# Base rows stored straight to the output, expert blocks adding to them by accumulating scatters

### Which function is being tuned?

```python
x = x + ga * attention(layernorm(x) * (1 + ca) + sa)
h = layernorm(x) * (1 + cb) + sb
shared  = (silu(h @ sg) * (h @ su)) @ sd
ids     = argmax(h @ gate_w)
xs      = h * sigmoid(max(h @ gate_w))
# rows of xs sorted by expert; e is the expert of a group of rows
routed  = (silu(xs @ rg[e]) * (xs @ ru[e])) @ rd[e]
out     = x + gb * (shared + routed)
```

### What was edited?

Sorted rows lose their base part: 258 words instead of 386, in the array in device memory, its blank rows, and the buffers they are loaded into. Each batch's base goes straight to the output with one plain DMA (`keep_base`), issued by SyncE for six batches and by ScalarE for the last two. The scatter of a batch into sorted order no longer waits for the shared expert. A block's result is multiplied by the gate alone, and GpSimd's scatter to the output adds it to what is there; GpSimd waits for all base stores ahead of the first of these. The pipeline's steps after batch 7 are replaced on every engine by a written-out order, `drain`, in which the position sort on VectorE and its small products on TensorE come before the last parts of the shared expert (the diff shows VectorE's `drain`). Of the matmuls that only keep TensorE busy there, 4 are left of 13.

```diff
-AWAKE_BEFORE_LAST, AWAKE_AFTER_LAST = 2, 11
+AWAKE_AFTER_LAST = 4
...
+S_XS, S_NUM, S_GATE = 0, C_NUM - C_XS, C_GATE - C_XS
+SORTED = ROW - C_XS
+
+LATE = 2
...
-        sorted_rows = nc.dram_tensor("sorted_rows", ((E + 1) * CAP, ROW), F32).ap()
+        sorted_rows = nc.dram_tensor("sorted_rows", ((E + 1) * CAP, SORTED), F32).ap()
...
-        rows_in = carve(RING, ROW)
+        rows_in = carve(RING, SORTED)
...
+        def keep_base(engine, b):
+            bk, before = product_of("down", b)
+            engine.wait_ge(q_out[bk], before + 1)
+            engine.dma_start(out_tok[:, b.k], tok[:, b.k, :, C_BASE:C_BASE + D]).then_inc(base_kept[b.k >= NB - LATE], 16)
...
+            sp.wait_ge(base_kept[0], 16 * (NB - LATE))
             sp.wait_ge(scattered, 16 * TILES * NB)
...
             def scatter(b, j):
...
                     pool.wait_ge(t_out[bk], before + 1)
                     pool.wait_ge(pos_done, b.k + 1)
-                    bk, before = product_of("down", b)
-                    pool.wait_ge(q_out[bk], before + 1)
...
-                    in_=tok[:, b.k, j], in_offset=None).then_inc(scattered, 16)
+                    in_=tok[:, b.k, j, C_XS:], in_offset=None).then_inc(scattered, 16)
...
             batches(step)
+            drain()
+            for n, batches_kept in enumerate((NB - LATE, LATE)):
+                pool.wait_ge(base_kept[n], 16 * batches_kept)
...
-                        in_=rows_out[:, r], in_offset=None, bounds_check=TOKENS - 1, oob_is_err=False).then_inc(unsorted[r], 16)
+                        in_=rows_out[:, r], in_offset=None, bounds_check=TOKENS - 1, oob_is_err=False,
+                        compute_op=ALU.add).then_inc(unsorted[r], 16)
...
+            def drain():
+                last = At(LAST)
...
+                choose(last)
+                shared_act(last + -1, 1)
+                score_of(last)
+                ranks_out(last)
+                shared_act(last + -1, 2)
+                shared_act(last + -1, 3)
+                sort()
+                shared_out(last + -1)
+                shared_act(last, 0)
+                shared_act(last, 1)
+                tables_out()
+                shared_act(last, 2)
+                shared_act(last, 3)
+                shared_out(last)
...
-                    V.tensor_tensor(rows_out[:, o.k % 4], RD[o.k % 2][:, 0:D], row[:, C_GATE:C_GATE + D], ALU.mult
-                                    ).then_inc(c_mul, 1)
-                    dve.wait_ge(c_mul, o.count(1, 1))
-                    V.tensor_tensor(rows_out[:, o.k % 4], rows_out[:, o.k % 4], row[:, C_BASE:C_BASE + D], ALU.add
+                    V.tensor_tensor(rows_out[:, o.k % 4], RD[o.k % 2][:, 0:D], row[:, S_GATE:S_GATE + D], ALU.mult
                                     ).then_inc(c_dout, 1)
```

### What did one profiled run look like?

One profiled execution on the slowest core, in us unless ns is written; L12 is line 12 of the kernel. 1 busy time (PEld: TensorE's weight loads), 2 busy tenths in 40 slices (PEclk: granted clock), 3 DMA queues, 4 the chain that ended last, 5 costly groups with the idle time before them and its releaser, 6 DMA issues.

```text
span 273.2 us, 5275 instructions
## 1 busy us (share of the span) xinstructions
PE 247.1 (90%) x1540; PEld 193.8 (71%) x1540; DVE 192.9 (71%) x674; ACT 111.5 (41%) x315; POOL 125.3 (46%) x147
## 2 busy tenths in 40 slices
PE   1689999999999999999999879998999999999940
PEld 1425586869779688797788867545999998776730
DVE  2633679899999999998888895662666655755540
ACT  2025545454372464534727142104444444455520
POOL 1331436341323735825444176350466655775570
PEclk9997999999999999999999997999999999999995
DMA  6999999999000110101139033237888899410000
GB/s 158 300 341 349 321 323 348 345 290 294 3 2 1 60 59 29 61 29 59 60 114 310 2 117 136 99 115 251 254 259 276 264 365 315 132 34 9 10 9 4
DMA packets 32535, 44.44 MB, mean 163 GB/s; under 512 B 4140, under 2 KB 27704, under 8 KB 32248
## 3 DMA queue, kind: packets, MB, share of 16 engines
q1 hardware_dynamic: 28920, 35.65, 42.9%
q0 software_dynamic: 3584, 8.42, 8.6%
HBM read 29.14 MB, written 19.11 MB: 177 GB/s over the span
## 4 chain that ended last, share of the span: by engine, by line
PE 60%; DMA 11%; issue 9%; DVE 9%; POOL 6%; ACT 2%; SPq 0%; POOLq 0%; DVEq 0%
PE bank L651 12%; PE bank L740 8%; DMA out<-tok 7%; PE bank L694 7%; PE bank L672 6%; PE bank L752 5%; POOL out L589 4%; PE bank L681 3%; PE bank L875 3%; PE bank L870 2%; PE bank L899 2%; PE bank L712 2%; PE bank L658 2%; PE bank L616 2%; DMA w_gu<-in_L_wmod 1%
## 5 line engine op out<-in xcount | busy, mean ns | idle before, releaser
L589 POOL DMA_INDIRECT out<-tok x48 | 47.4, 987 | 35.9 <-issue 18.5
L543 POOL TENSOR_TENSOR arena<-arena 128x512 f32<-128x512 f32 x16 | 20.3, 1268 | 45.9 <-issue 36.4
L556 POOL DMA_INDIRECT sorted_rows<-tok,pos_all x32 | 32.0, 1001 | 13.9 <-issue 7.3
L651 PE MATMUL bank<-arena,w_qk 128*128 128x512 f32 x64 | 35.6, 666 | 1.1 <-ACT arena L944 0.9
L740 PE MATMUL bank<-ht,w_sgu 128*128 128x256 f32 x128 | 33.3, 386 | 1.6 <-DVE sh_act_t L1249 0.9
L1381 DVE TENSOR_TENSOR tok<-tok,bank 128x256 f32<-128x256 f32 x48 | 20.1, 420 | 20.0 <-ACT tok L1071 14.6
L870 PE MATMUL bank<-tok,w_gu 128*128 128x128 f32 x256 | 33.9, 275 | 0.0
L899 PEld LDWEIGHTS bank<-arena,tok 128*128 128x128 f32 x192 | 26.4, 191 | 10.0 <-issue 9.0
L870 PEld LDWEIGHTS bank<-tok,w_gu 128*128 128x128 f32 x256 | 31.1, 192 | 0.2 <-issue 0.2
L899 PE MATMUL bank<-arena,tok 128*128 128x128 f32 (+1 forms) x192 | 29.5, 276 | 1.6 <-ACT tok L1076 1.1
L1071 ACT ACTIVATE tok<-bank 128x256 f32<-128x256 f32 x48 | 18.5, 385 | 26.5 <-PE bank L870 17.0
(11 more groups left out here) (137 smaller groups left out, 462.3 us busy)
## 6 DMA issues: line engine op xcount, KB each, us to landing
tok<-sorted_rows SPq DMA_DIRECT2D x48, 192.5 KB, 4.1
sorted_rows<-w_gu SPq DMA_DIRECT2D x1, 6352.5 KB, 24.2
w_gu<-in_L_ffn_routed_gate_w SPq DMA_DIRECT2D x4, 1024.0 KB, 13.1
w_gu<-in_L_ffn_routed_up_w SPq DMA_DIRECT2D x4, 1024.0 KB, 12.1
sorted_rows<-sorted_rows SPq DMA_DIRECT2D x16, 192.5 KB
tok<-in_L_attn_x SPq DMA_DIRECT2D x8, 256.0 KB, 5.3
out<-tok POOLq DMA_INDIRECT x48
tab<-in_table SPq DMA_DIRECT2D x1, 528.5 KB, 4.7
```

What stands on the lines that cost most here:

```text
L543: nc.gpsimd.tensor_tensor(qkt[:, b.k % 2, m], rope_parts[:, 2 * m], rope_parts[:, 2 * m + 1], ALU.add).then_inc(rot_done, 1)
L556: nc.gpsimd.indirect_dma_start(out=sorted_rows, out_offset=bass.IndirectOffsetOnAxis(ap=pos_all[:, b.k, j:j + 1], axis=0), in_=tok[:, b.k, ...
L589: nc.gpsimd.indirect_dma_start(out=out_rows, out_offset=bass.IndirectOffsetOnAxis(ap=rows_in[:, o.k % RING, C_NUM:C_NUM + 1].bitcast(I32), ...
L651: nc.tensor.matmul(to[:, :], w_qk[:, n], ht[:, b.k % 2], start=True, stop=True).then_inc(full, 1)
```

### What were the times without the change?

| | |
|---|---|
| median of 3 runs | 275.33 us (274.1 to 276.01) |
| profiled execution | 274.98 us, its span 273.2 us |
| busy: TensorE, VectorE, ScalarE, GpSimd | 90%, 71%, 41%, 46% |
| mean granted TensorE clock | 0.975 |
| last four scatters of sorted rows issued from | 178.27 us |
| first of 48 scatters to the output | 193.53 us |
| last of them | 265.32 us |
| hardware DMA queue / software DMA queue | 35.65 MB / 8.42 MB |

### What was predicted before the run?

The prediction took the chain of waits through the last batch's shared expert to bound the hand-over, and output buffers to matter only where they bind: 275.3 - 7 + 1, about 269 us, between 262 and 280.

### Faster or slower?

Slower: a run takes 8.7% more time than it did.

The changed kernel took 299.36 us (median of four runs, 297.5 to 302.8) against 274.89 us for the kernel before in the same session: a ratio of 1.087, 95% interval 1.081 to 1.093. The kernel is slower by 23.5 us. The profiled execution has a span of 295.6 us, 22.4 us over the 273.2 us of before.

The account below looks back on a forecast made before the run.

Parts of the forecast that it names:

- the cost of accumulation: Scatters to the output: each reads before it writes, so lands later; taken to cancel against sorted rows a third shorter.
- The hand-over from the last batch to the expert blocks: After the last batch: scatters into sorted order start 6.2 us earlier, positions perhaps another 1 us; 7 us off the end.
- The block stage's buffers: Block stage, four output buffers: VectorE waited 9.1 us before; later landings and freer DMA engines cancel, so no net change.
- the way to the other side: Block stage: landing takes some 10 us, some 20 blocks lose over 1 us each, near 292 us; slower by over 1% 0.22.
- The tail: End of the kernel: the last scatter to the output lands later, adding 1 us.
- the expected gain: Whole kernel: from 275.3 to about 269 us; faster by over 1% given 0.65.

### Why was the prediction wrong?

The forecast was 269 us, between 262 and 280; the kernel went from 274.9 to 299.4 us. Two terms of its sum failed, and the larger was missing altogether.

**The main cause: GpSimd needs 1.56 us to make an accumulating scatter, where a plain one takes 0.98.** The forecast took the cost of accumulation to be a later landing and nothing else, and set it off against shorter rows. It gave GpSimd the same time for each scatter as before. But GpSimd makes the 48 scatters to the output one after another, with 0.30 us between two: at 0.98 us it can issue one every 1.28 us and has to wait for blocks; at 1.56 us it can issue one every 1.86 us and the blocks wait for it. The stretch from the first to the last scatter grew from 71.8 to 87.5 us, 15.7 of the 22.4 us that the span gained. With plain scatters in place of accumulating ones (which leaves out the addition of the base), all else as changed, a scatter took 0.98 us again, the stretch 70.5 us, and the kernel 283.1 us. No row before gave the price of accumulating, but how little room there was could be read: GpSimd's timeline showed 0.98 us for a scatter and gaps of as little as 0.30 us, so the engine had 1.28 us of work in a block that TensorE finished in 1.45 us (0.11 + 0.89 + 0.45 in the chain of waits) or, for the 16 blocks of experts with over 128 tokens, 1.63. An operation that takes 0.6 us longer was bound to make it the slowest.

The Trainium skill, page "DMA: Bandwidth & Descriptors", section "Anatomy of one DMA — SWDGE (gpsimd) path", calls the generation of descriptors (the orders for the DMA engines) "small, variable" and says that many can be emitted before the cost shows. If GpSimd's time on a scatter is that generation, which the trace does not separate, this case does not agree: GpSimd spent 74.7 us on 48 accumulating scatters, and that work set the pace of the block stage. The same page's section "SWDGE vs HWDGE vs iDMA" lists accumulation during a DMA as possible from GpSimd only; no run here tried another engine.

**The hand-over from the last batch to the expert blocks: the forecast took 7 us off it, and it grew by 7.5 us.** The forecast said that the scatters into sorted order could start as soon as the positions are known, and that TensorE would wait only until about 181 us. The first half held: the last of these scatters started at 175.3 us instead of 182.1, and the loads of sorted rows at 177.8 us instead of 185.1. The second half rested on a number from the old order: that the last batch's base is ready at 177.5 us. The new order routes the last two batches before it finishes their shared parts, and puts VectorE's sort among them. VectorE came to the third-last batch's base only at 159.8 us (155.9 in the former order, all else as changed); TensorE waited 3.84 us for it, and its granted clock averaged 0.50 from 161.2 to 164 us, the lower of its two levels. The second-last batch's shared down product started at 173.1 us instead of 163.25, 9.9 us late, and the sort had begun only 1.2 us before. Then, beside the sort, TensorE was busy for 0.85 us of the 5 us from 175 us on, its granted clock averaged 0.53 over the following 5 us, and the last batch's shared down product started at 188.4 us instead of 174.0, 14.4 us late. So the rows waited for TensorE. With the former order of the last steps put back and everything else as changed, the first scatter to the output started at 190.9 us instead of 201.0, and the kernel took 288.1 us. In that order the gain of the ungated scatters and shorter rows can be seen. The loads of sorted rows went out at 179.7 us instead of 185.1, but the first scatter to the output came only 2.6 us earlier (190.9 against 193.5 in the kernel before) rather than 7, because idle matmuls and the sort's small products keep TensorE until 185 us.

Moving only the sort and its tables behind the last batch's base, within the new order, did not help (299.9 us in one run; the sort then stood in series behind the shared expert). The wait for the third-last batch's base stood there too, 3.84 us as before the move. That the delay starts with that base is read from the traces; no run moved that step alone, and how much each of the moved steps costs stays open.

**The block stage's buffers.** The forecast let the later landing and the lighter traffic cancel, and named as the way to the other side that each scatter would take some 10 us to land, so that four buffers bind and the kernel ends near 292 us. The direction was right and the mechanism wrong. In the profile the accumulating scatters landed 3.3 us after issue in the median (2.7 to 5.3), where plain ones in the same kernel took 2.5: accumulating does delay the landing, by 0.8 us. Against the kernel before, the landings on the chain of waits even became shorter, 3.0 to 4.9 us instead of 4.4 to 6.3 (the forecast read 4.9 to 6.3 there and passed over two shorter ones). VectorE's wait for buffers did grow from 9.1 to 48.1 us, but with eight buffers it fell to 28.1 us, and the scatters still took 87.5 us from first to last (297.0 us in one run). With plain scatters it was gone. The forecast had read the wait for buffers as a property of the DMA; in the changed kernel it is a property of GpSimd, the slowest stage behind the buffers.

**The tail.** The forecast added 1 us for the last scatter's landing. From the start of the last scatter to the end of the span it was 7.1 us, against 7.9 before; this term was too small to matter.

**Where the expected gain went.** It exists, but only 2.7 us of it: with the former order and plain scatters together the kernel took 272.0 us, against 274.7 for the kernel before (a ratio of 0.989, interval 0.983 to 0.996). That variant leaves out the addition of the base; it shows what base stores, ungated scatters and shorter rows bring here when nothing has to be paid for adding the base. The accumulating scatters cost some 15 us and the new order some 10 us on top (each by the kernel that undid it alone), and the two add up: 26.4 us undone together, 25.6 singly.

### What carries over to other kernels?

An engine that is not the bottleneck still has a shortest interval between its operations: before its operation is exchanged for another kind, put that interval beside the pace of the bottleneck (here 1.28 us against 1.45 to 1.63) and ask what the new kind costs the issuing engine, not only how late its data land. A long wait for buffers doesn't prove that there are too few of them or that the transfer is slow: look whether the engine that empties them ever pauses, and double the buffers if in doubt. When several engines' orders are rewritten, the time at which something was ready under the old order can't be used in the sum; follow the chain of the new order for the part that now comes last.

### What did the hardware show that was not expected?

A scatter of 128 rows of 512 bytes costs GpSimd 0.98 us plain and 1.56 us accumulating, and hardly varies: 1.554 to 1.611 us over all 48 in the changed kernel, in the busy part of the stage and when the DMA engines stood nearly idle at its end alike. So the traffic of the DMA engines does not explain it. What does change is the number of packets: in the software queue's record of the whole program there are 8,448 with accumulating scatters and 3,072 with plain ones, all else equal, for the same 6.3 MB: 112 more for each of the 48 scatters to the output. That the longer work on GpSimd comes from these further packets was not tested.
